# A transformer layer on eight cores: the absolute sums of the w2 chunks on VectorE instead of ScalarE

### What does this kernel compute?

```python
def weight_quant(w):
    scale = 1.0 / jnp.clip(jnp.mean(jnp.abs(w)), 1e-05)
    q = jnp.clip(jnp.round(w * scale), -1.0, 1.0) / scale
    return w + jax.lax.stop_gradient(q - w)

def bitlinear(x, w, b):
    xq = act_quant(rmsnorm(x))
    wq = weight_quant(w)
    return jnp.einsum('bsd,fd->bsf', xq, wq) + b

# x: (4, 4096, 1024), w1: (4096, 1024), w2: (1024, 4096)
x = x + attn(layernorm(x), Wq, Wk, Wv, Wo)
h = gelu(bitlinear(layernorm(x), w1, b1))
x = x + bitlinear(h, w2, b2)
```

### What does the change do?

ScalarE no longer touches w2 in the loop over tiles. VectorE reduces each chunk of w2, 1024 elements wide, with the absolute value applied and adds the result to the sum itself; the semaphore between the two engines goes. In the last stage the bias broadcast uses the PSUM tile of the second matmul instead of the two of the first, and TensorE waits for its end before the second matmul of tile 0 instead of before the first.

```diff
@@ VectorE, loop over tiles
                 for ch in (2 * i, 2 * i + 1):
-                    p = 2 * (ch % 4)
-                    e.wait_ge(SM["aWp"], ch + 1)
-                    e.tensor_tensor(wsum2[:], wsum2[:],
-                                    scr4[:, 8 + p:9 + p], ALU.add)
+                    e.wait_ge(SM[["dW2a", "dW2b", "dW2c"][ch % 3]],
+                              16 * (ch // 3 + 1))
+                    e.reduce_sum(wtmp1[:], w2st[ch % 3][:], axis=AX,
+                                 apply_absolute_value=True)
                     e.drain()
-                    e.tensor_tensor(wsum2[:], wsum2[:],
-                                    scr4[:, 9 + p:10 + p], ALU.add)
+                    e.tensor_tensor(wsum2[:], wsum2[:], wtmp1[:], ALU.add)
                     e.drain().then_inc(SM["vW2"], 1)
@@ ScalarE, loop over tiles
                              accum_out=sqb_t[:, i:i + 1])
                 e.drain().then_inc(SM["aP4a"], 1)
-                for ch in (2 * i, 2 * i + 1):
-                    p = 2 * (ch % 4)
-                    e.wait_ge(SM[["dW2a", "dW2b", "dW2c"][ch % 3]],
-                              16 * (ch // 3 + 1))
-                    if ch >= 4:
-                        e.wait_ge(SM["vW2"], ch - 3)
-                    e.activation(ps3_sq[:], w2st[ch % 3][:, 0:512], AF.Abs,
-                                 accum_out=scr4[:, 8 + p:9 + p])
-                    e.drain()
-                    e.activation(ps3_sq[:], w2st[ch % 3][:, 512:1024],
-                                 AF.Abs, accum_out=scr4[:, 9 + p:10 + p])
-                    e.drain().then_inc(SM["aWp"], 1)
@@ TensorE, start of the last stage
-                e.matmul(ps4_b1[0][:], ones_f1[:], outb[0][0:1, 0:512],
+                e.matmul(ps4_b2[:, 0:512], ones_f1[:], outb[0][0:1, 0:512],
                          start=True, stop=True, skip_group_check=True)
-                e.matmul(ps4_b1[1][:], ones_f1[:], outb[0][0:1, 512:1024],
+                e.matmul(ps4_b2[:, 512:1024], ones_f1[:],
+                         outb[0][0:1, 512:1024],
@@ VectorE, start of the last stage
-                e.tensor_copy(bdst[:, off:off + 512], ps4_b1[0][:])
-                e.tensor_copy(bdst[:, off + 512:off + 1024], ps4_b1[1][:])
+                e.tensor_copy(bdst[:, off:off + 512], ps4_b2[:, 0:512])
+                e.tensor_copy(bdst[:, off + 512:off + 1024],
+                              ps4_b2[:, 512:1024])
@@ TensorE, matmuls of tile t
             def part_a1_mm(t):
                 e.wait_ge(SM["vTE"], 8 * (t + 1))
-                if t == 0:
-                    e.wait_ge(SM["vC2"], 5)
                 bl1_range(t, range(0, 4))
...
                 if t == 0:
                     e.wait_ge(SM["vW2q"], 32)
+                    e.wait_ge(SM["vC2"], 5)
                 else:
                     e.wait_ge(SM["vOU"], t)
```

More of the change, by code:

```diff
@@ L74, in build_nc @@
             "dWO", "dWOb", "vCVo", "dXQa", "dXQb", "pY", "vY1", "dY1a", "dY1b",
-            "dW2a", "dW2b", "dW2c", "vW2", "aW2", "aWp",
+            "dW2a", "dW2b", "dW2c", "vW2", "aW2",
             "dYLa", "dYLb", "dYLc", "vP4a", "aP4a", "pIC", "vIC", "vW2q", "dB",
```

### What did one profiled run look like?

How to read it: one execution, slowest core, us unless ns; L and a number is a source line. 1 busy time by engine, 2 the same in 40 slices (tenths; PEclk the granted TensorE clock), 3 DMA queues, 4 the chain that set the end, 5 groups by cost and what they waited for, 6 DMA issues and landing times.

```text
span 2882.9 us, 33315 instructions; the slowest of 8 cores (2865.8 to 2882.9 us)
## 1 busy us (share of the span) xinstructions
PE 2223.2 (77%) x8854; PEld 761.5 (26%) x8940; DVE 1033.3 (36%) x1941; ACT 1647.5 (57%) x2267; POOL 180.7 (6%) x345
## 2 busy tenths in 40 slices
PE   4779998788888888888888888343037888888887
PEld 1323333222222222222222222111013334333333
DVE  2334445311111111102222210344536666666664
ACT  3301112489998898999988899233414434434342
POOL 4211111000000000000000000100200000000000
PEclk7799999888988898998988899676558889888888
DMA  9643334301011010102111100554510000000000
GB/s 162 87 59 59 59 59 77 92 23 44 30 31 51 30 51 23 44 1 66 44 59 37 37 30 1 154 187 155 189 67 1 30 19 26 30 16 30 30 16 23
DMA packets 72196, 160.58 MB, mean 56 GB/s; under 512 B 8144, under 2 KB 41040, under 8 KB 70736
## 3 DMA queue, kind: packets, MB, share of 16 engines
q0 software_dynamic: 48544, 104.90, 15.8%
q1 hardware_dynamic: 23472, 53.55, 5.1%
HBM read 158.42 MB, written 29.36 MB: 65 GB/s over the span
## 4 chain that ended last, share of the span: by engine, by line
PE 40%; ACT 30%; issue 11%; DVE 10%; DMA 7%; ACTq 1%; DVEq 1%; POOL 0%; POOLq 0%; SPq 0%
ACT Et L686 24%; PE ps_b L1282 8%; PE ps_b L1330 8%; PE ps_k L405 5%; PE ps_v L380 4%; PE ps_tr L1315 3%; DMA xb<-x_fm 3%; PE ps_cA L621 2%; PE ps_S L656 2%; PE ps_cB L627 2%; DMA w2st<-w2T 2%; DVE q1fm L1165 1%; PE ps_k L412 1%; PE ps_n L421 1%; DVE h_sc L1243 1%
## 5 line engine op out<-in xcount | busy, mean ns | idle before, releaser
L686 ACT ACTIVATE Et<-ps_S,negG 128x1024 bf16<-128x1024 f32 x1024 | 1047.8, 1173 | 86.1 <-PE ps_S L661 79.1
L656 PE MATMUL ps_S<-Qp,Kp 64*128 64x512 bf16 x1024 | 411.8, 407 | 122.3 <-ACT Et L686 72.2
L621 PE MATMUL ps_cA<-Et,V_sb 128*65 128x512 bf16 x1024 | 436.5, 426 | 43.7 <-DVEq L768 37.1
L661 PE MATMUL ps_S<-Qp,Kp 64*128 64x512 bf16 x1024 | 423.2, 418 | 0.0
L627 PE MATMUL ps_cB<-Et,V_sb 128*65 128x512 bf16 x1024 | 414.3, 405 | 0.0
L756 DVE COPY rlbc<-ps_rl 64x512 f32<-64x512 f32 x32 | 21.8, 683 | 766.0 <-PE ps_rl L638 766.0
L1282 PE MATMUL ps_b<-w1q,q1fm 128*128 128x512 bf16 x992 | 249.2, 414 | 6.9 <-issue 4.8
L656 PEld LDWEIGHTS ps_S<-Qp,Kp 64*128 64x128 bf16 x1024 | 93.4, 94 | 597.7 <-issue 597.7
L493 ACT ACTIVATE ksq<-krot 128x512 bf16<-128x512 bf16 x96 | 60.4, 629 | 300.5 <-DVEq L461 300.5
L1330 PE MATMUL ps_b<-w2q,q2fm 128*128 128x512 bf16 x1007 | 225.1, 382 | 3.3 <-DVEq L1197 2.4
L621 PEld LDWEIGHTS ps_cA<-Et,V_sb 128*65 128x65 bf16 x1024 | 113.3, 111 | 302.2 <-issue 295.6
(11 more groups left out here) (197 smaller groups left out, 2175.9 us busy)
## 6 DMA issues: line engine op xcount, KB each, us to landing
w1st_<-w1T POOLq DMA_DIRECT2D x64, 512.0 KB, 4.2
w2st<-w2T POOLq DMA_DIRECT2D x64, 512.0 KB, 4.5
xb<-x_fm POOLq DMA_DIRECT2D x64, 128.0 KB, 9.2
xr<-x_fm POOLq DMA_DIRECT2D x64, 128.0 KB, 6.8
kscr<-krot SPq DMA_DIRECT2D x64, 128.0 KB, 1.9
Kp<-kscr SPq DMA_DIRECT2D x8, 1024.0 KB, 4.9
xq<-x_tmq SPq DMA_DIRECT2D x16, 512.0 KB, 6.7
y1scr<-y1r SPq DMA_DIRECT2D x16, 512.0 KB, 5.9
```

The source lines that it names most:

```text
L621: e.matmul(ps2_cA[:], V_sb[:, jj * VBLK + (2 * m) * VW: jj * VBLK + (2 * m) * VW + VW], Et[itp % 4][:, 0:512], start=(jj == 0), stop=(jj = ...
L656: e.matmul(ps2_S[it % 2][:, 0:512], Kp[m % 2][0:64, j * 128:(j + 1) * 128], Qp[m % 2][0:64, qh * 512:(qh + 1) * 512], start=True, stop=Tru ...
L661: e.matmul(ps2_S[it % 2][:, 512:1024], Kp[m % 2][64:128, j * 128:(j + 1) * 128], Qp[m % 2][64:128, qh * 512:(qh + 1) * 512], start=True, s ...
L686: e.activation(Et[it % 4][:], ps2_S[it % 2][:], AF.Exp, bias=negG[:, m:m + 1], scale=1.0).then_inc(SM["aEX"], 1)
```

### How fast was the old version?

| | us |
|---|---|
| time, median of 3 runs | 2885.13 (2883.13 to 2888.07) |
| the profiled execution, its own time | 2884.47 |
| its span, slowest core | 2882.9 (cores: 2865.8 to 2882.9) |
| TensorE busy | 2223.2 (77%) |
| VectorE busy | 1033.3 (36%) |
| ScalarE busy | 1647.5 (57%) |
| load of a w2 chunk (512 KB), issue to landing, median of 64 | 4.5 |

### What was expected?

VectorE's program order, with its waits for ScalarE, was taken to bound the loop over tiles. Fourteen gaps at 32 us, the first about 3 and the last about 2.6 gave 2885 - 38 = 2847 us, range 2840 to 2859.

### Faster or slower?

The kernel now needs 1.2% less time.

| | before | changed |
|---|---|---|
| time, median | 2886.38 us | 2848.78 us |
| ratio, 95% interval | | 0.9881 (0.9854 to 0.9908) |
| span of the profiled execution | 2882.9 us | 2842.0 us |
| first to last tile's first pass (L861), all eight cores | 174.3 to 174.6 us | 138.1 us |
| first main matmul of the last stage to the end, mean of eight cores | 724.3 us | 723.8 us |

Medians are of 10 executions before and 9 after, slow ones among them, while a ratio compares the fast executions alone, since in some executions, whatever the kernel, the cores of one die show a lower granted clock and the time is some per cent longer.

What follows compares the result with a forecast made beforehand.

Steps and rivals of the forecast that it cites:

- What bounded the loop: Loop making y1 and summing |w2|: VectorE's program order sets the pace, waiting 77.5 us for ScalarE in 31 waits.
- The sum: Loop over tiles: VectorE's gap falls from 6.01 to 3.7 us, 2.3 us saved a tile, 38 us in all.
- The fourteen ordinary gaps: VectorE's gaps between max pass and next tile's first pass: 2.3 us saved in each, 32 us together.
- the first, with ScalarE's table load in it: First gap of the loop, lengthened by a load of ScalarE's table: about 3 us saved.
- the last: Last gap of VectorE in the loop over tiles: about 2.6 us saved.
- That nothing new ends the wait: Loop over tiles: the 9.2 us period stays above TensorE's sixteen matmuls (6.3 us) and a w2 chunk's landing (4.5 us).
- The broadcast at 0 us: Last stage: VectorE's copies precede the first quantised tile anyhow, so TensorE's moved wait is already met: 0 us.
- The clock: TensorE in the last stage: a shorter pause could lower its granted clock of about 0.8, costing 0 to 10 us.
- its strongest contrary case: Last stage's clock 5 to 6% lower over some 700 us gives back the 38 us: about 2887 us.
- the clock of the changed stage: TensorE's granted clock in the stage making y1 and summing |w2|: put at 0.5 to 0.7.

### Why was the prediction right?

**What bounded the loop.** The prediction said that VectorE's program order set the pace of the loop over 16 tiles, and that it stood waiting for ScalarE, which squared the tile and then summed two w2 chunks one after the other. That is the main cause of the outcome: VectorE waited 77.5 us for ScalarE in the loop before, and not at all after. Not all of that is gained, since VectorE now does the sums itself: from the start of the loop to the w2 scale it was idle 72.9 us less and busy 34.0 us more, which leaves 38.9 us. With the sums moved to VectorE and nothing else changed the ratio was 0.9859 (0.983 to 0.9888), the same within the intervals as the whole diff's 0.9881 (0.9854 to 0.9908), and the loop from first to last tile took 138.1 us in both.

**The sum.** The prediction priced the gap between VectorE's max pass over a tile and its first pass over the next at 3.7 us after, against 6.01 before; the trace shows 3.68. The fourteen ordinary gaps were to give 32 us and gave 32.8; the first, with ScalarE's table load in it, about 3 and gave 3.5 (7.03 to 3.52); the last 2.6 and gave 2.6. Together 38.9 us against 38 forecast: the loop up to the w2 scale took 147.0 us instead of 185.9. The medians differ by 37.6 us (2886.38 to 2848.78), and 2847 had been forecast. That the total came so near is partly luck: the ratio stands for 34 us, and its interval for 27 to 42. The sum is borne out by the start times in the loop, not by the total.

VectorE's price could be read ahead of time from its own reductions of 1024 elements in the same loop: 1.22 us on other data, 1.22 us on w2. The Trainium skill gives (N+151)/0.96 ns for an fp32 `tensor_tensor` addition of N elements on VectorE (VectorE: DVE Perf Modes, "The TRN2 errata"), an estimate of 1224 ns for 1024 elements; this case's tensor additions took 1.225 us and agree with it.

**That nothing new ends the wait.** The prediction said that neither TensorE nor a load would. Both held: TensorE still waited 49.9 us for VectorE, and VectorE for no load. When each reduction of the changed kernel was made twice, adding 39 us of VectorE work over the 15 intervals, the loop grew by 38.4 us, so VectorE's work counts there nearly one to one.

**The broadcast at 0 us.** The prediction gave nothing for the bias broadcast through another PSUM tile, since VectorE makes its bias copies ahead of the first quantised tile anyhow. With only the broadcast changed the ratio was 1.0006 (0.9979 to 1.0034). TensorE was freed of a wait for VectorE's bias copies, but the transposed tile that its matmuls need is made by VectorE behind those same copies: in the changed kernel the last of them ended at 2110.3 us, the first quantising pass began at 2110.51, and the first main matmul at 2117.6.

**The clock.** The prediction allowed up to 10 us for a lower clock of TensorE in the last stage after a shorter pause, and all 38 in its strongest contrary case; no row showed which way the clock would go. It didn't happen: the granted clock of that stage, a mix of the 1.2 and 2.4 GHz levels, was 0.84 of full speed before and after, and the stage took 724.3 us before and 723.8 after, mean of eight cores. The prediction also put the clock of the changed stage at 0.5 to 0.7; in the loop itself it was 0.72, and the 0.50 belongs to the stretches behind it.

**What the prediction didn't see.** It priced a move between engines, and the move was not needed; the order was what cost time. ScalarE sat idle 6.5 us in each tile ahead of the squares, waiting for the max pass, as in this row of the kernel before, and its chunk sums depend on nothing in the tile:

```profile
1909.83 0.60 ACT L944 ACTIVATE ps_sq<-y1r 128x512 f32<-128x512 f32 x1 [6.50 <-DVEq L874]
```

With the sums left on ScalarE but placed in front of that wait, the kernel took 2817.22 us, ratio 0.9768 (0.9739 to 0.9796), about twice the gain of the change. The gap of VectorE tells why: 6.01 us with the sums behind the squares, 3.68 us with the sums on VectorE, 1.55 us with the sums on ScalarE ahead of the squares. The stretch from the first tile to the w2 scale fell from 185.9 to 119.9 us, which is 66.0 of the 67 us that this ratio stands for. By price alone VectorE is the cheaper engine, since a chunk costs 1.22 us in one VectorE reduction and 1.6 us in two ScalarE halves of 0.60 + 0.19 us; but VectorE set the pace, and ScalarE had idle time. The Trainium skill advises VectorE rather than ScalarE for plain arithmetic such as additions (ScalarE: Activation LUTs, "Rules for kernel authors"); in this kernel the sums left on ScalarE gave the lower time, 2817.22 against 2848.78 us. The skill also says that the queues of ScalarE and VectorE are strictly first in, first out (PSUM — Partial Sum Buffer, "Engine vs sequencer instructions"); the traces agree, in that the same sums cost VectorE 77.5 us of waiting behind the squares and 8.4 us in front of them.

### What carries over to other kernels?

When the engine that sets the pace stands in a wait, look at what the engine it waits for does just before, and whether that work could have been done while that engine itself was idle. Moving it over to the pacing engine adds its full time there (2.44 us of reductions in VectorE's gap of 3.68 us in each tile), while moving it ahead on its own engine left only the small additions (1.55 us), until late loads set the next limit. Price such a change by the gap between two fixed instructions of one period (6.01 us to 3.68 us here) times the number of periods, since the forecast 38 us came within 1 us of the 38.9 measured in the loop. A wait that is moved or removed is worth nothing if the same engine must pass a later point of the other engine's order anyway, as TensorE's wait for the bias copies showed (ratio 1.0006).

### What did the hardware show that was not expected?

The tighter the loop ran, the higher TensorE's granted clock in it: 0.73 at 174.4 us from first to last tile in the kernel before, 0.78 at 138.1 us in the changed one, 0.86 at 112.9 us with the sums on ScalarE ahead of the squares. TensorE's busy time for the loop's matmuls fell with it, from 79.6 to 75.6 to 64.8 us. Sixteen matmuls at a stretch took 4.92 to 6.32 us in the kernel before, and 3.61 us in 8 tiles of the tightest loop. Nothing came of it in the time, as TensorE waited for VectorE in all three. The loads of w2 in the loop took a median of 3.7 us from issue to landing before and 5.9 us in the tightest loop, while the rate went from 172 to 265 GB/s; no run tried the rate by itself.
